# Two attention stages and a mixture of experts on Trainium2: a second buffer for transposed inputs, a reordered second stage, logits copied by VectorE from the output product's bank

## The chip, the cores and the metric

The kernel runs on one core of one Trainium2 chip. The metric is the time of one execution on the device, in microseconds (us). Three runs of the kernel before took 2323.46, 2326.64 and 2326.68 us; the median is 2326.64. Engines: PE is the matmul engine (PEld its weight loads), DVE the vector engine, ACT the scalar engine, POOL GpSimd, SP the engine that issues most DMAs. Each has its own in-order queue; they meet through semaphores.

## The reference

Two layers of cross attention and routed experts over 32 tiles of 128 tokens, width 256, 16 heads of 16:

```
x = x + xattn0(layernorm(x), ctx, ctx, mask)    # biases, mask, scale 1/4
x = x + ffn0(layernorm(x))                      # router over 4 experts, top 2, inner width 1024
x = x + xattn1(layernorm(x), ctx, ctx)          # layernorm of q and k with gamma and beta, scale 1/16
x = x + ffn1(layernorm(x))                      # shared expert, 8 routed ones, top 2, inner width 512

xattn: q = Q @ Wq; k = C @ Wk; v = C @ Wv
       out = softmax(q k^T * scale + mask) v, by head; out @ Wo + bo
router: logits = layernorm(x) @ router_w; probs = softmax(logits); top 2, renormalised
```

All of it is computed in float32.

## The kernel before

`layer` runs, for each layer, the stages `attention`, `router`, `dispatch` (or the shared expert) and `experts`. The change lies in `attention` alone, which runs twice: the first stage (layer 0, `first` is true, some 15 to 350 us) and the second (layer 1, some 1220 to 1670 us). A stage is software-pipelined over 32 tiles by hand: every engine has a body (`body_first`, `body_second`) that lists what it does in iteration i for tiles i-4 to i+4, and `over_range` (L136) runs it for i from -4: unrolled at both ends, in between in a hardware loop of two iterations per turn, p being the parity. Nothing schedules but this order and the semaphores.

For one tile the steps are, on PE: `xn_transpose` (the normalised input to PSUM), `q_product`, `k_product`, `v_product`; in the second stage `k_transpose` and `q_transpose` after the layernorm of q and k; `scores` (16 heads into four banks); `weights_transpose` j = 0 to 3 (four heads each, through the banks PT[0] and PT[1] in turn); `weigh` j (weights times values into bank O); `back_transpose`, `out_transpose`, `out_product` (attention output times Wo, into bank G), `xr_transpose` and `router_product` (the updated x to the router's logits).

ACT copies between PSUM and SBUF: `xnt` (xnT), `kt`, `qt`, `v`, `pt` (the transposed weights), `ao` (aoT), `ot` (oT), `xrt` (routerT), `logits`; it normalises q and k (`qk_normalise`) and does the exps (`exps` j). DVE takes maxima and subtracts them (`maximum`, `subtract`), or in the first stage scales and masks (`scale`), evacuates the queries (`q_evacuate`), takes statistics (`qk_stats` and others), divides (`sums`, `divide`) and adds the output product to x (`update`). POOL takes the inverse roots, the affine part of the layernorms and in the first stage the subtraction of maxima. SP loads the contexts and the last layer's results, writes zeros to the slots and stores x.

What the change touches: xnT has one buffer (L165), so `xnt(t)` waits for `q_done` of tile t-1 (L649). The banks are chosen in L195 to L198: V is the value product's bank, G in the second stage, and L the logits' bank, G in the first stage and PT[1] in the second:

```
V, L = (PT[1], G) if first else (G, PT[1])
```

In the second stage ACT's iteration begins with `logits(i - 5)`, `ot(i - 2)`, `xrt(i - 4)`, `pt(i - 1, 0)`. PE's iteration begins with `weights_transpose` 0 and 1 of tile i-1, both after the scores of tile i.

## Time and profile before

| | |
|---|---|
| median of 3 runs | 2326.64 us (2323.46 to 2326.68) |
| the profiled execution | 2318.74 us, of which span 2316.9 us |
| PE busy | 1916.5 us, 83% of the span |
| PE weight loads busy | 1550.5 us, 67% |
| DVE busy | 1759.5 us, 76% |
| ACT busy | 1412.4 us, 61% |
| POOL busy | 1435.9 us, 62% |
| mean granted clock | 0.941 |

The span runs from the first to the last instruction; the execution's own time has 1.8 us more around it. Shares are averages over stages that have different limits, so a change in one stage is read from that stretch of the trace. The ends of matmuls are modelled. A row's idle time in brackets is that of its engine ahead of the instruction.

### The profile page before, as it was taken

How to read it: one execution, taken by the hardware profiler on the slowest of the kernel's cores; microseconds unless marked ns; L12 is line 12 of the kernel's file. 1: busy time of each engine (PE TensorE's matmuls, PEld its weight loads, DVE VectorE, ACT ScalarE, POOL GpSimd, SP SyncE). 2: the span in 40 equal slices, each digit the busy share in tenths (PEclk: the TensorE clock that was granted, in tenths of full speed). 3: DMA queues.
4: the chain of work that ended last, by engine and by line, in shares of the span. 5: the costliest groups of instructions: out<-in, count | busy, mean ns of one | idle time of the engine just before them, and what ended most of it. 6: DMA issues, size and time to landing. Idle time of an engine off the chain costs nothing. (4 is left out here: it accounts for less than half of the span.)

```text
span 2316.9 us, 50581 instructions
## 1 busy us (share of the span) xinstructions
PE 1916.5 (83%) x14492; PEld 1550.5 (67%) x14492; DVE 1759.5 (76%) x2861; ACT 1412.4 (61%) x2761; POOL 1435.9 (62%) x1712
## 2 busy tenths in 40 slices
PE   6999991089999999999957888888739989999991
PEld 5788870067777777777745666666538878787781
DVE  4777774389999999999954555555355569999994
ACT  3666660078887878888734555555412258888880
POOL 4777763757676776767655555555213338888881
PEclk9999995599999999999978999999869999999996
DMA  6511111210000000000027311111011121111116
GB/s 225 174 55 55 55 45 46 105 25 25 25 25 23 25 25 25 25 25 23 25 57 242 109 62 54 54 62 52 22 48 52 55 41 47 50 50 50 45 48 229
DMA packets 133195, 143.88 MB, mean 62 GB/s; under 512 B 30032, under 2 KB 117968, under 8 KB 133136
## 3 DMA queue, kind: packets, MB, share of 16 engines
q1 hardware_dynamic: 116144, 103.94, 14.9%
q0 software_dynamic: 12768, 35.01, 4.2%
q10 hardware_dynamic: 4224, 4.19, 0.5%
q8 instruction: 30, 0.49, 0.1%
q14 instruction: 29, 0.24, 0.0%
HBM read 77.30 MB, written 57.42 MB: 58 GB/s over the span
## 5 line engine op out<-in xcount | busy, mean ns | idle before, releaser
L54 DVE TENSOR_TENSOR f0r_wu_low<-W,f0r_wu_high 128x1024 fp32r<-128x1024 f32 x134 | 326.4, 2436 | 28.4 <-ACT f0r_wu_high L1410 28.4
L1556 POOL TENSOR_TENSOR f0r_wd_low<-W,f0r_wd_high 128x1024 fp32r<-128x1024 f32 x134 | 322.3, 2405 | 0.0
L1410 ACT CAST f0r_wg_high<-W 128x1024 fp32r x134 | 141.8, 1058 | 129.2 <-PEq L85 103.8
L1555 POOL TENSOR_TENSOR f0r_tock<-eps 128x1 f32<-128x1 f32 x134 | 62.2, 464 | 220.8 <-ACT f0r_wd_high L1410 218.7
L692 ACT COPY a_weightsT<-bank 128x512 f32<-128x512 f32 x256 | 149.1, 596 | 69.4 <-PE bank L874 68.9
L54 DVE TENSOR_TENSOR f0r_wg_low<-W,f0r_wg_high 128x1024 fp32r<-128x1024 f32 x134 | 162.1, 1210 | 13.5 <-ACT f0r_wg_high L1410 13.5
L687 ACT ACTIVATE a_scores<-a_scores 128x512 f32<-128x512 f32 x256 | 162.0, 647 | 14.5 <-POOL a_scores L362 14.1
L1556 POOL TENSOR_TENSOR f1r_wd_low<-W,f1r_wd_high 128x1024 fp32r<-128x1024 f32 x71 | 170.0, 2394 | 0.0
L54 DVE TENSOR_TENSOR f1r_wu_low<-W,f1r_wu_high 128x1024 fp32r<-128x1024 f32 x71 | 160.6, 2262 | 2.6 <-ACT f1r_wu_high L1410 1.2
L362 POOL TENSOR_TENSOR a_scores<-a_scores,a_mx 128x512 f32<-128x512 f32 x128 | 131.7, 1040 | 48.4 <-DVE a_mx L499 48.2
L874 PE MATMUL bank<-ident,a_scores 128*128 128x128 f32 x1024 | 155.4, 282 | 3.2 <-issue 3.2
L1389 ACT ACTIVATE f0r_sg<-bank 128x512 f32<-128x512 f32 x134 | 80.2, 599 | 108.9 <-PE bank L1314 108.9
L1410 ACT CAST f0r_wd_high<-W 128x1024 fp32r x134 | 143.1, 1068 | 0.0
L1410 ACT CAST f0r_wu_high<-W 128x1024 fp32r x134 | 142.0, 1060 | 0.0
L1203 POOL DMA_INDIRECT slots_in<-f1s_xin,m_slot x64 | 61.5, 962 | 128.2 <-DVE f1s_xin L1214 92.7
L874 PEld LDWEIGHTS bank<-ident,a_scores 128*128 128x128 f32 x1024 | 115.3, 145 | 30.9 <-issue 25.8
L1561 POOL DMA_INDIRECT results<-f1r_y,f1r_index x71 | 124.4, 1753 | 12.2 <-issue 8.7
L886 PE MATMUL bank<-a_weightsT,a_vsb 128*32 128x128 f32 x2048 | 103.1, 284 | 30.3 <-ACT a_weightsT L692 29.0
L1561 POOL DMA_INDIRECT results<-f0r_y,f0r_index x67 | 118.2, 1764 | 11.4 <-issue 6.0
L1314 PE MATMUL bank<-f0r_wd_high,f0r_hT_low 128*128 128x256 f32 x536 | 92.6, 295 | 32.9 <-DVE f0r_hT_low L54 32.8
L1304 PE MATMUL bank<-ident,f0r_xin 128*128 128x128 f32 x134 | 26.1, 277 | 99.8 <-DMA f0r_xin<-slots_in 99.8
L1314 PEld LDWEIGHTS bank<-f0r_wd_high,f0r_hT_low 128*128 128x128 f32 x536 | 72.6, 189 | 46.3 <-DVE f0r_hT_low L54 46.3
(297 smaller groups left out, 6004.1 us busy)
## 6 DMA issues: line engine op xcount, KB each, us to landing
slots_in<-zeros SPq DMA_DIRECT2D x64, 258.0 KB, 3.0
W<-L_ffn_w SPq DMA_DIRECT2D x3, 4096.0 KB, 20.6
f1r_xin<-slots_in SPq DMA_DIRECT2D x71, 128.0 KB, 2.2
f0r_xin<-slots_in SPq DMA_DIRECT2D x67, 128.0 KB, 2.0
a_ctxT<-ctx SPq DMA_DIRECT2D x64, 128.0 KB, 2.5
X<-a_xw SPq DMA_DIRECT2D x64, 128.0 KB, 2.0
a_zin<-results SPq DMA_DIRECT2D x32, 256.0 KB, 2.7
W<-results SPq DMA_DIRECT2D x16, 512.0 KB, 10.3
```

Of the source, the lines that this page charges most:

```text
L54: return dve.tensor_tensor(out, whole, high.bitcast(F32), ALU.subtract)
L362: pool.tensor_tensor(s, s, m, ALU.subtract).then_inc(shifted, 1)
L687: act.activation(SM[:, p, j, :], SM[:, p, j, :], ACT.Exp, scale=1.0 if first else D ** -0.5).then_inc(probs, 1)
L692: act.copy(PTs[:, j % 2, :], PT[j % 2][:]).then_inc(pt_copied, 1)
L874: last = pe.transpose(PT[j % 2][:, x * P:(x + 1) * P], SM[:, p, j, x * P:(x + 1) * P], ident[:])
L886: last = pe.matmul(O[x * VROW:(x + 1) * VROW, j * P:(j + 1) * P], vsb[:, p, h, :], PTs[:, j % 2, x * P:(x + 1) * P], start=True, stop=True)
L1314: last = pe.matmul(out, lhs(a, c), w[b][:, c, :], start=start and number == 0 and c == 0, stop=stop and number == 2 and c == chunks - 1)
L1389: act.activation(sg[:, r, :], Gb[r][:], ACT.Silu).then_inc(silu_done, 1)
L1410: act.copy(out, piece(which, u, e)).then_inc(w_high[which], 1)
L1555: pool.tensor_tensor(tock[:, slot:slot + 1], core.eps[:], core.eps[:], ALU.add)
L1556: pool.tensor_tensor(wd[1][:, slot], piece(2, u, e), wd[0][:, slot].bitcast(F32), ALU.subtract).then_inc(w_split[2], 1)
L1561: pool.indirect_dma_start(out=st["z"], out_offset=bass.IndirectOffsetOnAxis(ap=index[:, p:p + 1], axis=0), in_=y[:, p, :], in_offset=None) ...
```

## The change

- xnT gets two buffers; `xnt(t)` waits for the query product of tile t-2, no longer of t-1.
- The logits go to columns 256 on of bank G in both stages (in the first stage they had its columns 0 on), and DVE copies them, between its update and its next operation; ACT's copy is gone. `router_product` takes place right after `out_product`, one iteration later than before in the first stage. Waits on these steps are added: `out_product`, `q_product` or `v_product` and `update` wait for the logits' copies or products.
- In the second stage `weights_transpose(i, p, 0)` moves from the start of the next iteration to between `q_transpose(i + 1)` and `scores(i + 1)`, and its copy `pt(i, 0)` on ACT to between `exps` 2 and 3. `back_transpose` moves ahead of the query and key products, and `ao` on ACT ahead of `v`, `xnt` and `kt`.
- The hardware loops of all engines begin at i = 6 (before: 4, and 6 on PE and ACT in the second stage).

Below, the instructions of the hardware loop of the second stage, in queue order; rows of registers and waits (REGISTER_ALU, ISA) are among them. On PE, from the transposition of the input (`a_xz`) to the scores (`a_kT,a_qT`), before:

```order
L793 MATMUL bank<-ident,a_xz 128x128 x2
L798 MATMUL bank<-a_wq,a_xnT 128x256 x2
L815 ISA
L798 MATMUL bank<-a_wk,a_ctxT 128x256 x2
L893 MATMUL bank<-ident,a_aoT 128x128 x4
L34 REGISTER_ALU
L845 MATMUL bank<-ident,a_qpad 128x128 x4
L856 MATMUL bank<-a_kT,a_qT 128x128 x16
```

and now:

```order
L791 MATMUL bank<-ident,a_xz 128x128 x2
L889 MATMUL bank<-ident,a_aoT 128x128 x4
L796 MATMUL bank<-a_wq,a_xnT 128x256 x2
L813 ISA
L796 MATMUL bank<-a_wk,a_ctxT 128x256 x2
L34 REGISTER_ALU
L843 MATMUL bank<-ident,a_qpad 128x128 x4
L859 REGISTER_ALU
L870 MATMUL bank<-ident,a_scores 128x128 x4
L854 MATMUL bank<-a_kT,a_qT 128x128 x16
```

The back transposes (`a_aoT`) now stand ahead of the query and key products, and four transpositions of weights (`a_scores`) stand between the queries' (`a_qpad`) and the scores. On PE, from the out transpose (`a_osb`) on, over the end of the iteration, before:

```order
L899 MATMUL bank<-ident,a_osb 128x128 x2
L911 REGISTER_ALU
L919 MATMUL bank<-ident,a_xw 128x128 x2
L798 MATMUL bank<-a_rw,a_routerT 128x8 x2
L861 REGISTER_ALU
L874 MATMUL bank<-ident,a_scores 128x128 x4
L861 REGISTER_ALU
L874 MATMUL bank<-ident,a_scores 128x128 x4
L886 MATMUL bank<-a_weightsT,a_vsb 32x128 x4
```

and now:

```order
L895 MATMUL bank<-ident,a_osb 128x128 x2
L917 MATMUL bank<-ident,a_xw 128x128 x2
L859 REGISTER_ALU
L870 MATMUL bank<-ident,a_scores 128x128 x4
L882 MATMUL bank<-a_weightsT,a_vsb 32x128 x4
L859 REGISTER_ALU
L870 MATMUL bank<-ident,a_scores 128x128 x4
L882 MATMUL bank<-a_weightsT,a_vsb 32x128 x4
L905 REGISTER_ALU
L796 MATMUL bank<-a_wo,a_oT 128x256 x2
L796 MATMUL bank<-a_rw,a_routerT 128x8 x2
```

Of the two transpositions of weights ahead of the first weighing (`a_vsb`) one is left, and the router product (`a_rw`) has gone from here to behind the out product (`a_wo`). On ACT, from the value copy or the back transposes' copy to the end of the iteration, before:

```order
L683 COPY a_vsb<-bank 128x16x16
L648 REGISTER_ALU
L34 REGISTER_ALU
L650 COPY a_xnT<-bank 128x256
L673 COPY a_kT<-bank 128x256
L697 COPY a_aoT<-bank 128x512
L678 COPY a_qT<-bank 128x512
L686 REGISTER_ALU
L687 ACTIVATE a_scores<-a_scores 128x512
L686 REGISTER_ALU
L687 ACTIVATE a_scores<-a_scores 128x512
```

and now:

```order
L708 COPY a_aoT<-bank 128x512
L694 COPY a_vsb<-bank 128x16x16
L659 REGISTER_ALU
L661 COPY a_xnT<-bank 128x256
L684 COPY a_kT<-bank 128x256
L689 COPY a_qT<-bank 128x512
L697 REGISTER_ALU
L698 ACTIVATE a_scores<-a_scores 128x512
L34 REGISTER_ALU
L703 COPY a_weightsT<-bank 128x512
L697 REGISTER_ALU
L698 ACTIVATE a_scores<-a_scores 128x512
```

The copy of aoT is ahead of the value copy, a copy of weights (`a_weightsT`) stands between the last two exps; the logits' copy, which began the iteration before (its rows stand behind these), is gone.

The diff, cut to its core:

```diff
-    first, low, high, last = -4, behind + behind % 2, n - 4, n + behind
+    first, low, high, last = -4, behind + 2, n - 4, n + behind
...
-        xnT = sb("xnT", [P, KC, P])
+        xnT = sb("xnT", [P, 2, KC, P])
...
-        V, L = (PT[1], G) if first else (G, PT[1])
+        V = PT[1] if first else G
...
                 dve.wait_ge(op_done, t + 1)
                 wait(dve, xrt_done, t - 1)
                 wait(dve, x_kept[p], 8 * (t - p))
+                wait(dve, lg_done, t - 1)
                 dve.wait_ge(xb_ready, t + 1)
                 dve.tensor_tensor(xw[:, p, :], X[:, t, :], G[:, 0:D], ALU.add).then_inc(x_updated, 1)
+            def logits(t):
+                dve.wait_ge(lg_done, t + 1)
+                dve.wait_ge(op_done, upto(t + 3))
+                dve.tensor_scalar(st["logits"][:, t, :], G[:, D:D + E], 1.0, None, ALU.mult).then_inc(lg_copied, 1)
 
             def new_stats(t, p):
                 wait(dve, n_kept, t - 1)
...
+                if on(i - 4):
+                    logits(i - 4)
+                if on(i - 2):
...
+                if on(i - 4):
+                    logits(i - 4)
                 if on(i):
...
         def _(act):
...
-            def xnt(t):
+            def xnt(t, p):
...
-                wait(act, q_done, t)
-                act.copy(flat(xnT), PT[0][:, 0:D]).then_inc(xnt_copied, 1)
+                wait(act, q_done, t - 1)
+                act.copy(xnT[:, p].rearrange("p c k -> p (c k)"), PT[0][:, 0:D]).then_inc(xnt_copied, 1)
...
-            def logits(t):
-                act.wait_ge(x_loaded[0], 16)
-                act.wait_ge(lg_done, t + 1)
-                act.copy(st["logits"][:, t, :], L[:, 0:E]).then_inc(lg_copied, 1)
...
             def body_first(i, p):
-                if on(i - 4):
-                    logits(i - 4)
                 if on(i - 2):
...
                     exps(i, p, 3)
 
             def body_second(i, p):
-                if on(i - 5):
-                    logits(i - 5)
                 if on(i - 2):
                     ot(i - 2)
                 if on(i - 4):
                     xrt(i - 4)
                 if on(i - 1):
-                    pt(i - 1, 0)
+                    pt(i - 1, 1)
                 if on(i + 1):
                     qk_normalise(i + 1)
-                if on(i - 1):
-                    pt(i - 1, 1)
                 if on(i):
                     exps(i, p, 0)
                 if on(i - 1):
...
                     exps(i, p, 1)
                 if on(i - 1):
                     pt(i - 1, 3)
+                    ao(i - 1)
                 if on(i + 1):
                     v(i + 1, 1 - p)
                 if on(i + 3):
-                    xnt(i + 3)
+                    xnt(i + 3, 1 - p)
                 if on(i + 1):
                     kt(i + 1)
-                if on(i - 1):
-                    ao(i - 1)
-                if on(i + 1):
                     qt(i + 1)
                 if on(i):
                     exps(i, p, 2)
-                if on(i):
+                    pt(i, 0)
                     exps(i, p, 3)
-            over_range(act, nt, 4 if first else 6, body_first if first else body_second)
+            over_range(act, nt, 4, body_first if first else body_second)
 
         @block.tensor
         def _(pe):
...
-            def q_product(t):
+            def q_product(t, p):
...
-                    wait(pe, lg_copied, t - 4)
+                    wait(pe, lg_copied, t - 5)
...
-                        last = project(G[:, m * P:(m + 1) * P], lambda c: wq[:, c, m * P:(m + 1) * P], lambda c: xnT[:, c, :])
+                        last = project(G[:, m * P:(m + 1) * P], lambda c: wq[:, c, m * P:(m + 1) * P], lambda c: xnT[:, p, c, :])
...
-                    last = project(G[:, 0:D], lambda c: xnT[:, c, :], lambda c: wq[:, c, :])
+                    last = project(G[:, 0:D], lambda c: xnT[:, p, c, :], lambda c: wq[:, c, :])
...
+                    wait(pe, lg_copied, t - 4)
...
             def q_transpose(t):
...
-                wait(pe, lg_copied, t - 5)
...
-                    if not first:
-                        wait(pe, lg_copied, t - 3)
...
             def out_product(t):
...
+                wait(pe, x_updated, t)
+                wait(pe, lg_copied, t - 2)
...
             def router_product(t):
...
+                pe.wait_ge(x_updated, upto(t + 2))
...
-                    pe.wait_ge(x_updated, upto(t + 2))
+                    pe.wait_ge(kt_ready, upto(t + 6))
...
-                    pe.wait_ge(qt_ready, upto(t + 6))
-                project(L[:, 0:E], lambda c: xrT[:, c, :], lambda c: rw[:, c, :]).then_inc(lg_done, 1)
+                    pe.wait_ge(qk_norm, upto(t + 6, 2))
+                project(G[:, D:D + E], lambda c: xrT[:, c, :], lambda c: rw[:, c, :]).then_inc(lg_done, 1)
...
                     back_transpose(i - 1)
                 if on(i - 2):
                     out_product(i - 2)
+                if on(i - 4):
+                    router_product(i - 4)
                 if on(i + 1):
                     scores(i + 1)
                 if on(i - 1):
                     out_transpose(i - 1)
-                if on(i - 3):
-                    router_product(i - 3)
 
             def body_second(i, p):
                 q = 1 - p
...
                 if isinstance(i, int) and i == -2:
                     pe.wait_ge(prepared, 1)
                 if on(i - 1):
-                    weights_transpose(i - 1, q, 0)
                     weights_transpose(i - 1, q, 1)
-                if on(i - 1):
                     weigh(i - 1, q, 0)
                     weights_transpose(i - 1, q, 2)
                     weigh(i - 1, q, 1)
                 if on(i - 2):
                     out_product(i - 2)
+                if on(i - 4):
+                    router_product(i - 4)
                 if on(i - 1):
                     weights_transpose(i - 1, q, 3)
                     weigh(i - 1, q, 2)
...
                     k_transpose(i + 1)
                 if on(i + 3):
                     xn_transpose(i + 3, q)
-                if on(i + 2):
-                    q_product(i + 2)
-                    k_product(i + 2, p, 8 * (i + 2) - 8 * p + 16)
                 if on(i - 1):
                     back_transpose(i - 1)
+                if on(i + 2):
+                    q_product(i + 2, p)
+                    k_product(i + 2, p, 8 * (i + 2) - 8 * p + 16)
                 if on(i + 1):
                     q_transpose(i + 1)
+                if on(i):
+                    weights_transpose(i, p, 0)
+                if on(i + 1):
                     scores(i + 1)
                 if on(i - 1):
                     out_transpose(i - 1)
                 if on(i - 3):
                     xr_transpose(i - 3, q)
-                if on(i - 4):
-                    router_product(i - 4)
             pe.wait_ge(w_loaded, 48)
-            over_range(pe, nt, 4 if first else 6, body_first if first else body_second)
+            over_range(pe, nt, 4, body_first if first else body_second)
 
 
 class Moe:
```

## Rows read from the trace of the kernel before

In a timeline a row has the start and the duration in us, the engine, the line, the operation, what it writes and reads, shapes, how many instructions, and in brackets the idle time ahead of it with what ended it.

**Rows 1.** Busy time by stretch: us, then PE, PEld, DVE, ACT, POOL busy (instructions), PEclk, DMA share, GB/s
```profile
200.00:300.00 100.00, 98.65 (x1190) 81.43 (x1190) 79.11 (x171) 68.70 (x161) 76.54 (x131) 1.00 0.16 53
...
1420.00:1520.00 100.00, 84.00 (x859) 60.77 (x857) 58.62 (x139) 58.27 (x136) 57.71 (x133) 1.00 0.17 55
```

**Rows 2.** Timeline, PE: starts of three tiles' scores, first attention stage
```profile
205.11 1.17 PE L856 MATMUL bank<-a_kT,a_qT 32*128 32x128 f32 x32
...
215.28 1.17 PE L856 MATMUL bank<-a_kT,a_qT 32*128 32x128 f32 x32
...
225.03 1.17 PE L856 MATMUL bank<-a_kT,a_qT 32*128 32x128 f32 x32
```

**Rows 3.** Timeline, PE: starts of three tiles' scores, second attention stage
```profile
1308.34 1.17 PE L856 MATMUL bank<-a_kT,a_qT 32*128 32x128 f32 x32 [0.67 <-ACT a_qT L678]
...
1457.97 1.17 PE L856 MATMUL bank<-a_kT,a_qT 32*128 32x128 f32 x32 [0.67 <-ACT a_qT L678]
...
1607.57 1.17 PE L856 MATMUL bank<-a_kT,a_qT 32*128 32x128 f32 x32 [0.67 <-ACT a_qT L678]
```

**Rows 4.** View of waits, second stage, 1320 to 1620: total, times, longest
```profile
PE bank L886 <- ACT a_weightsT L692: 19.9, 56, 0.6
```

**Rows 5.** Timeline of one tile, second stage, by engine
```profile
1459.08 0.44 PE L899 MATMUL bank<-ident,a_osb 128*128 128x128 f32 x2
...
1459.46 0.53 PEld L798 LDWEIGHTS bank<-a_rw,a_routerT 128*128 128x128 f32 x4
...
1460.26 0.17 ACT L716 COPY m_logits<-bank 128x8 f32 x1 [1.29 <-PE bank L798]
...
1460.63 0.38 ACT L711 COPY a_routerT<-bank 128x256 f32<-128x256 f32 x1
...
1461.55 0.43 PE L886 MATMUL bank<-a_weightsT,a_vsb 128*32 128x128 f32 x8 [0.35 <-ACT a_weightsT L692]
...
1463.12 1.13 PE L798 MATMUL bank<-a_wo,a_oT 128*128 128x256 f32 x4
...
1465.36 0.43 PE L886 MATMUL bank<-a_weightsT,a_vsb 128*32 128x128 f32 x8 [0.32 <-ACT a_weightsT L692]
...
1465.72 1.13 PE L798 MATMUL bank<-a_wv,a_ctxT 128*128 128x256 f32 x4
...
1467.37 0.73 PEld L798 LDWEIGHTS bank<-a_wq,a_xnT 128*128 128x128 f32 x4 [0.33 <-issue]
...
1467.40 1.10 PE L798 MATMUL bank<-a_wq,a_xnT 128*128 128x256 f32 x4
...
1468.34 1.03 PE L798 MATMUL bank<-a_wk,a_ctxT 128*128 128x256 f32 x4
...
1468.60 0.37 ACT L650 COPY a_xnT<-bank 128x256 f32<-128x256 f32 x1 [1.34 <-PE bank L798]
...
1469.58 0.76 DVE L477 BATCH_NORM_STATS2 a_qkst<-bank 128x6 f32<-128x256 f32 x2 [2.37 <-PE bank L798]
...
1469.79 0.66 PE L893 MATMUL bank<-ident,a_aoT 128*128 128x128 f32 x4 [0.42 <-ACT a_aoT L697]
...
1470.91 0.58 ACT L678 COPY a_qT<-bank 128x512 f32<-128x512 f32 x1 [1.18 <-PE bank L845]
...
1471.40 0.41 DVE L516 TENSOR_TENSOR a_osb<-bank,a_rsum 128x256 f32<-128x256 f32 x1
```

**Rows 6.** Timeline, DVE: reciprocal of 16 columns of a bank, first stage
```profile
204.35 0.26 DVE L511 RECIPROCAL a_rsum<-bank 128x16 f32<-128x16 f32 x1 [1.39 <-PE bank L893]
```

**Rows 7.** Timeline, ACT: normalisation of q and k, second stage
```profile
1475.05 0.86 ACT L666 ACTIVATE a_qkn<-bank,a_qkrs 128x256 f32<-128x256 f32 x2
```

**Rows 8.** Timeline, DVE and PE, first stage: scaling, query evacuation, key product
```profile
217.13 1.29 DVE L489 SCALAR_TENSOR_TENSOR a_scores<-bank,a_mask 128x512 f32<-128x512 f32 x2
...
219.03 0.88 DVE L467 SCALAR_TENSOR_TENSOR a_qT<-bank,a_half,a_bq_half 128x256 f32<-128x256 f32 x2
...
220.60 0.97 PEld L798 LDWEIGHTS bank<-a_ctxT,a_wk 128*128 128x128 f32 x8
```

4 lines of the change are left out of this document (2 added, 2 removed).

## The prediction

> **What bounds the kernel now.** I read the busy time by stretch first. In the first attention stage PE is busy 98.65 of 100 us, in the second only 84.00, and no other engine there is above 58.7 [rows 1]. So the second stage has a chain of waits through several engines, and the first has a full PE. Next I took the starts of one group per tile, the scores: in the first stage they lie 10.17 and 9.75 us apart in turn [rows 2] (the loop holds two tiles, so 0.42 us go to its branch); in the second there are 22 intervals between 1308.34 and 1607.57, 13.60 each [rows 3]; 32 tiles have 31 intervals, so 9 are outside. PE's 16% idle is 2.2 us of such a tile. The view of waits puts 19.9 us in 300, 0.9 a tile, before the weighing matmuls, on ACT [rows 4]; the tile's rows show the rest: 0.67 before the scores, 0.42 before the back transposes, on ACT too [rows 3, 5]. That is 2.0 of the 2.2. The timeline of one tile says why [rows 5]. ACT copies weights' transpositions, xnT, kT, aoT, qT in a fixed order, and two copies wait for late things. xnT waits 1.34 us for the whole next query product, since it has one buffer; aoT stands behind it, so the back transposes start at 1469.79, 0.42 late. qT is copied after the last PE work ahead of the scores, so PE idles through the 0.58 us of the copy. A tile later ACT starts its logits copy at 1460.26 only, when the router product is done, and oT, routerT and the weights' first copy queue behind it; the first weighing waits 0.35.
>
> **The change, with t = 0 at the start of the scores, second stage.** PE's total work is unchanged: 32 times the same matmuls. No DMA is added; SP's loads, zero fills and stores keep their order, and POOL's queue too, so they only move with the semaphores they follow. ACT loses its logits copy of 0.17 us; DVE gains one. No row shows a DVE copy of that size; ACT's 0.17 [rows 5] and DVE's reciprocal of 16 columns from a bank, 0.26 [rows 6], bound it, and I take 0.2, in between.
>
> *Out transpose.* It needs the division. DVE runs from the key product's start (1468.34) through the statistics (1469.58) to the division's end (1471.81), 3.47 us [rows 5]. What is left between the key product and the scores is now the product's own 0.94 (as from query to key product, 1467.40 to 1468.34), query transposes to the copy 0.63 (eight transposes took 1.12 from 1469.79 to the copy at 1470.91: half, and the tail of the matmul ahead), the copy 0.58 and 0.06 to the scores: 2.21 us [rows 5]. The back transposes have gone from there, the early weights' transposition (also some 0.57) lies under the copy. So DVE's division ends 1.26 after the scores start, and the out transpose starts at 1.3 rather than 1.11 (1457.97 to 1459.08) [rows 3, 5]. This is the stall that is late next.
>
> *To the first weighing.* ACT is done with the exps at about 1.6: before, at 1.0 (its idle time ahead of the logits copy begins at 1458.97), plus 0.6 for the early weights' copy. So it is free. Out transpose ends 1.74, oT starts 1.85, routerT 0.27 later (logits at 1460.26, 0.10 for it, then oT, and routerT at 1460.63), done 2.5: weighing starts 2.56, against 3.58 before (1461.55) [rows 5]. PE has filled 1.3 to 2.4 with out transpose, x transpose and one weights' transposition.
>
> *To the out product.* Weighing (0.36, from 1465.36 to 1465.72) and a transposition of four (0.56) make 0.92, so the second weighing starts 3.5 and ends its loads 3.86. ACT copies piece 1 at 2.5, from about 3.0 normalises q and k (0.86), ready 3.83 [rows 7]. The out product waits for that: 3.9, before it was 5.15 (1463.12) [rows 5]. Here ACT is just in time.
>
> *To the scores.* From out product to last weighing 2.24 us (1463.12 to 1465.36), plus 0.53, the router product's loads (1459.46), now between them: 6.67 [rows 5]. Then 0.36 to the value product, 7.03. Value to query product took 1.68 with 0.33 of waiting for the value copy; now the back transposes (0.57) fill that wait: 1.35, 0.10 as matmuls start behind their loads, and 0.57 put the query product at 9.05, the key product at 9.99 and the scores at 12.20 [rows 5]. aoT is copied at about 7.2 to 7.8, before the back transposes at 8.5, so that wait is gone, and with two buffers xnT waits for nothing recent.
>
> *Logits on DVE.* They stand behind the update, whose operand is done at 3.9 + 1.13. The router product ends about 5.4, logits by 5.65, and the remaining maxima and subtractions end by 7.6; DVE then stood idle for 2.37 us before, until the statistics' products were there, and covers them [rows 5]. The next value product waits for the logits, at 7.03: 1.3 us to spare. SP's store and its next loads hang on the update, which is earlier than before.
>
> *The loop's branch.* In the first stage a full PE pays 0.42 every second tile [rows 2]. In the second it hid in stalls; with PE nearly full I charge half of 0.42 to each tile: 12.41. (Bounds 0 and 0.42.)
>
> The gain is 13.60 - 12.41 = 1.19 for 22 tiles, 26.2 us. The other 9 intervals, where the pipe fills and drains or is unrolled, have fewer of the waits: half, 0.6 each, 5.4 us (0 to 1.2 each). First stage: router product and scores swap, same sum; one loop turn less, 0.4 us gained. DVE's query evacuation ends at 219.91 and the key product that needs it starts at 220.60 [rows 8], so DVE's new 0.2 fits in 0.69. The scores finish 0.53 later (router ahead), but DVE came to them 0.68 after their end (215.28 + 1.17 to 217.13) [rows 2, 8]. Extra semaphore waits on PE: unrolled and looped tiles have run at the same 9.75 between branches, so I put them at nothing; cover is PE's full queue, and should 0.1 us a tile show in both stages it costs 6 us. Router, expert and final stages are not touched. **Sum: 26.2 + 5.4 + 0.4 = 32.0 us.** The profiled execution took 2318.74 (span 2316.9 and 1.8 around it), so 2286.7 on its scale; it ran 7.9 below the median 2326.64, and I forecast against that median: 2294.6.
>
> **Rivals.**
> *Small gain (0.17).* The logits and three products now share bank G, and each guard is a semaphore for the whole bank. If router product, logits and update run 1.3 us later than worked out, or ACT reaches the normalisation later (it is only just in time), each tenth goes straight into the PE loop. For it: the second stage is a ring of four engines and my spare times are worked out, not seen. Against: the nearest of the spare times, 1.3 us for the logits, is six times the copy. Gain 0.2 to 0.7 a tile: 5 to 20 us, time 2307 to 2322.
> The Trainium skill (PSUM — Partial Sum Buffer, "PSUM bank collisions raise a hardware error") says that a different address in the same bank and quadrant still collides and has to be guarded; it speaks against this move of the logits, which no wait would tie to the out product in another bank. Were the guards to cost what the logits' place in ACT's queue costs now (0.74 us from the out transpose's end, 1459.52, to the logits copy, 1460.26), the sum would lose 0.7 us a tile, some 22 of the 32.
> *All stalls go (0.07).* Nothing like the out transpose's 0.2 or the branch remains; all 2.2 idle us a tile come back: 48 us and up to 10 from the other intervals. Time 2269 to 2282. Against: the copy of qT still ends the queries' way.
> *PE is less full than it looks (0.02).* Matmul ends are modelled; weight loads are busy only 60.8 of 100 us in the second stage against 81.4 in the first, full one [rows 1]. If 81.4 were reachable, a tile would take 13.60 x 60.8 / 81.4 = 10.2 us, a gain of 3.4: 75 us over 22 tiles, time 2240 to 2252. Against: of the 12.2 us worked out above at most 0.9 are waits, and the projections outlast their loads (0.94 from one to the next, of which 0.73 are loads) [rows 5]. The Trainium skill (Trainium Kernel Development and Optimization, opening note on reading a trace) holds that matmul busy is a bad measure of nearness to the limit and weight-load busy a good one; by it the gain would be this one.
> *Nothing moves (0.03).* The ring is held by what was not moved: DVE's statistics, POOL's root, ACT's normalisation, POOL's scaling, key transposes. Against: ACT starts the normalisation without idle time ahead of it [rows 7], straight behind a copy of its own, so DVE's and POOL's part was there earlier.
> *Slower (0.05).* First stage, k_product behind q_evacuate on DVE. If the logits copy stalls DVE for its router product, all of DVE's order moves, and past 0.69 us of delay every tenth costs a PE that is full there 3.2 us over 32 tiles. It undoes the 32 us at 1.7 us of delay a tile; at 1.9 the time is 2333. For it: the copy and three more operations stand in front of the scaling. Against: the router product follows the out product immediately, and DVE idles about 1.4 us a tile for the back transposes [rows 6].
>
> **How the numbers follow.** My forecast (0.66) spans gains of 20 to 45 us: bounds of the branch, of the 9 intervals, of 0.1 us errors at three joints. That is 2282 to 2307. To hold 8 in 10, the range takes in the upper half of the small gain and a little of the full one: 2279 to 2315. A measurement here tells about 0.2%, 4.7 us. Faster by more: 0.66 + 0.07 + 0.02 + nearly all of 0.17, so 0.91; within: 0.04; slower: 0.05.
>
> **What would show it.** Score starts 12.2 and 12.6 us apart in the second stage, 9.75 and 10.17 in the first; PE busy near 92% in the second; the wait before the back transposes gone, that before the scores under 0.2, a wait on the division before the out transposes, none of ACT for the query product. Wrong if the tile stays above 13.2, if PE waits before the value product (the logits guard), or if the first stage's interval grows.

## The result, and the profile after

The changed kernel takes 2266.97 us (median of 4 runs, 2262.39 to 2269.11) against 2326.43 (2323.46 to 2326.68): ratio 0.9745, 95% interval 0.9726 to 0.9763. The forecast of 2294.6 had the direction right and the size wrong, and its range ended at 2279. The profiled executions took 2269.11 and 2318.74 us, 49.6 apart, against a predicted 32.0.

Busy time by stretch, after (columns as in [rows 1]):

```profile
200.00:300.00 100.00, 100.00 (x1223) 85.39 (x1222) 81.78 (x186) 69.85 (x156) 78.65 (x135) 1.00 0.16 53
1420.00:1520.00 100.00, 92.07 (x964) 71.85 (x964) 65.61 (x167) 63.85 (x141) 65.17 (x154) 1.00 0.22 71
```

PE went from 84.00 to 92.07 busy in the second stage, as predicted; but also from 98.65 to 100.00 in the first [rows 1], where nothing was expected. The starts of the scores lie 11.81 and 11.97 to 12.03 us apart in turn in the second stage (22 intervals: 261.74 us, 11.90 each, before 299.23, 13.60 each), and 9.69 in the first, where [rows 2] show 9.75 and 10.17. One tile of the second stage, timeline by engine, after:

```profile
1461.02 1.17 PE L854 MATMUL bank<-a_kT,a_qT 32*128 32x128 f32 x32 [0.24 <-ACT a_qT L689]
...
1461.70 0.41 DVE L516 TENSOR_TENSOR a_osb<-bank,a_rsum 128x256 f32<-128x256 f32 x1
...
1462.16 0.44 PE L895 MATMUL bank<-ident,a_osb 128*128 128x128 f32 x2
...
1463.69 0.43 PE L882 MATMUL bank<-a_weightsT,a_vsb 128*32 128x128 f32 x8 [0.43 <-ACT a_routerT L722]
...
1464.99 1.13 PE L796 MATMUL bank<-a_wo,a_oT 128*128 128x256 f32 x4
1465.95 0.51 PE L796 MATMUL bank<-a_rw,a_routerT 128*128 128x8 f32 x4
1466.32 0.64 PE L870 MATMUL bank<-ident,a_scores 128*128 128x128 f32 x4
...
1466.80 0.42 DVE L526 TENSOR_TENSOR a_xw<-X,bank 128x256 f32<-128x256 f32 x1 [1.46 <-PE bank L796]
...
1467.14 0.16 DVE L531 TENSOR_SCALAR m_logits<-bank 128x8 f32 x1
...
1467.63 0.43 PE L882 MATMUL bank<-a_weightsT,a_vsb 128*32 128x128 f32 x8 [0.32 <-ACT a_weightsT L703]
...
1467.98 1.13 PE L796 MATMUL bank<-a_wv,a_ctxT 128*128 128x256 f32 x4
...
1469.17 0.38 PE L791 MATMUL bank<-ident,a_xz 128*128 128x128 f32 x2
1469.39 0.60 PE L889 MATMUL bank<-ident,a_aoT 128*128 128x128 f32 x4
...
1469.59 0.37 ACT L661 COPY a_xnT<-bank 128x256 f32<-128x256 f32 x1
...
1469.83 1.03 PE L796 MATMUL bank<-a_wq,a_xnT 128*128 128x256 f32 x4
...
1470.69 1.03 PE L796 MATMUL bank<-a_wk,a_ctxT 128*128 128x256 f32 x4
...
1472.19 0.59 ACT L689 COPY a_qT<-bank 128x512 f32<-128x512 f32 x1 [1.96 <-PE bank L843]
...
1472.83 0.94 PE L854 MATMUL bank<-a_kT,a_qT 32*128 32x128 f32 x22 [0.24 <-ACT a_qT L689]
```

Against [rows 5]: xnT is copied without waiting for a product, the back transposes have no wait, and the scores wait 0.24 for qT's copy, not 0.67, since the early weights' transposition fills the rest. The logits' copy takes DVE 0.16 us. The waits that are left are in the view of waits (PE, 1320 to 1540, after; total, times, longest):

```profile
PE bank L882 <- ACT a_weightsT L703: 6.1, 19, 0.3
PE bank L882 <- ACT a_routerT L722: 4.3, 10, 0.4
PE bank L854 <- ACT a_qT L689: 4.3, 18, 0.2
PE bank L870 <- issue: 2.7, 9, 0.3
```

One tile of each attention stage is much longer than its neighbours. Timeline, PE, first stage, after, and below it stretches of 4 us with the granted clock third from the end (1.00 is 2.4 GHz, 0.50 the lower level of 1.2 GHz):

```profile
73.61 1.17 PE L854 MATMUL bank<-a_kT,a_qT 32*128 32x128 f32 x32
...
81.97 2.08 PE L796 MATMUL bank<-a_ctxT,a_wk 128*128 128x128 f32 x8 [3.17 <-DMA a_ctxT<-ctx]
...
85.90 1.91 PE L796 MATMUL bank<-a_wv,a_ctxT 128*128 128x256 f32 x4
...
89.38 1.17 PE L854 MATMUL bank<-a_kT,a_qT 32*128 32x128 f32 x32
```

```profile
76.00:80.00 4.00, 2.80 (x33) 1.88 (x31) 3.96 (x8) 2.40 (x5) 2.52 (x4) 1.00 1.10 351
80.00:84.00 4.00, 2.03 (x12) 1.81 (x12) 0.80 (x2) 0.00 (x0) 3.06 (x6) 0.61 0.52 168
84.00:88.00 4.00, 4.00 (x29) 3.12 (x29) 0.00 (x0) 2.17 (x6) 0.00 (x0) 0.54 0.00 0
88.00:92.00 4.00, 4.00 (x57) 3.76 (x56) 2.76 (x10) 2.54 (x7) 2.20 (x6) 1.00 0.10 33
```

This tile took 15.77 us; its like in the trace of before took 11.58. The DMA share is at its full in 76 to 80, and SP's rows show what stands ahead of the context: SP issues the experts' three loads of 4 MB in iterations 1 to 3, and its next small store is held at the issue for 10.93 us, with the context's load behind it:

```profile
64.33 10.93 SPq L253 DMA_DIRECT2D X<-a_xw  x1
75.31 0.59 SPq L241 DMA_DIRECT2D a_ctxT<-ctx  x1
```

The kernel before has the same stall, smaller: its store is held 9.48 us, PE waits 1.57 for the context, and the clock stays at 1.00 in 80 to 84 and in 84 to 88. SP and PE, before:

```profile
64.81 9.48 SPq L253 DMA_DIRECT2D X<-a_xw  x1
...
80.97 1.16 PE L798 MATMUL bank<-a_ctxT,a_wk 128*128 128x128 f32 x8 [1.57 <-DMA a_ctxT<-ctx]
```

Of the 49.5 us between the two spans, the scores of the second stage account for 42.6 (37.5 in the 22 steady intervals, 5.1 in the other 9), everything behind its last scores for 5.3 (3.4 of them ahead of the shared expert), the first stage for 2.4 (5.5 gained in 20 steady intervals, 4.2 lost in the long tile, 1.1 gained elsewhere); between the stages 0.8 was lost.

### The profile page after: what moved, and what is told of

The parts are those of the page before. It is cut to its first block and busy times, and to the rows that moved or that the text cites. A ratio compares the mean times of both kernels' runs of the same rounds, so it can differ in the third digit from the quotient of the medians.

```text
span 2267.4 us, 50475 instructions
## 1 busy us (share of the span) xinstructions
PE 1901.6 (84%) x14492; PEld 1561.2 (69%) x14492; DVE 1757.4 (78%) x2925; ACT 1410.3 (62%) x2697; POOL 1437.6 (63%) x1712
## 5 line engine op out<-in xcount | busy, mean ns | idle before, releaser
L54 DVE TENSOR_TENSOR f0r_wg_low<-W,f0r_wg_high 128x1024 fp32r<-128x1024 f32 x134 | 162.2, 1211 | 13.6 <-ACT f0r_wg_high L1410 13.4
L1561 POOL DMA_INDIRECT results<-f1r_y,f1r_index x71 | 124.5, 1753 | 12.2 <-issue 9.6
L1561 POOL DMA_INDIRECT results<-f0r_y,f0r_index x67 | 118.4, 1768 | 11.2 <-issue 5.3
```

Of the source, the lines that this page charges most:

```text
L54: return dve.tensor_tensor(out, whole, high.bitcast(F32), ALU.subtract)
L1561: pool.indirect_dma_start(out=st["z"], out_offset=bass.IndirectOffsetOnAxis(ap=index[:, p:p + 1], axis=0), in_=y[:, p, :], in_offset=None) ...
```

## The experiments

Each was timed beside the kernel before on the same chip, and the ratio is to that; the times of different runs can come from different chips. "Steady intervals" are the sums of the intervals from scores 8 to 28 in the first stage (20) and from 6 to 28 in the second (22), counted from 0 and read from each trace; they are those of the second stage where nothing else is said. First, both kernels again, unedited.

> The kernel before, unchanged, run again. The two profiled executions lie 49.6 us apart (2318.74 and 2269.11), the medians 59.5. If the profiled execution of before was a low one by chance, its profile here takes 2323 to 2327 us. If a profiled execution of before is always some 8 us short of its timed runs, it takes 2319 again.

Measured: 2320.91 us median of 10 (2317.04 to 2323.66), ratio 0.9993 (0.9983 to 1.0003), the profiled execution 2319.68. So a profiled execution is not always 8 us short: this one is 1.2 below its median, and here it is the unprofiled runs that are lower than the 2323 to 2327 of the first four. Steady intervals 199.3 and 299.15; the long tile of the first stage is 13.28 here, 11.58 in the first trace.

> The changed kernel, unchanged, as the anchor for the variants of this call. Expected 2265 to 2269 us in its runs and its profile, 0.974 to 0.976 of before, with second-stage tiles of 11.81 and 12.03 us, and the same 15.8 and 15.9 us for the one tile per attention stage that falls behind the experts' weights' loads.

Measured: 2264.75, ratio 0.9755 (0.9739 to 0.9772); long tiles 13.79 and 14.85, where the first trace has 15.77 and 15.93. Steady intervals repeat within 0.3 us, the long tiles don't. In the first stage they run from 11.1 to 15.8 over the traces whose experts' loads are whole, with the first stage changed (11.2 to 15.8) as without (11.1 to 15.6): the 4.2 us between the two first traces lie within that scatter and aren't shown to be the change's. In the second stage the four traces whose steady tile is 13.4 or 13.6 us (*before*, *before_again*, *router_inside*, *logits_alone*) have none that stands out, and the faster ones have one of 13.5 to 17.3, so there a faster tile meets the loads.

**The parts undone one at a time, in the changed kernel.** xnT with one buffer:

```diff
-                wait(act, q_done, t - 1)
+                wait(act, q_done, t)
-                act.copy(xnT[:, p].rearrange(...
+                act.copy(xnT[:, 0].rearrange(...
...
```

> xnT back to one buffer, all else as changed. Theory: the buffer gives nothing by itself now, because the query product ends some 1.0 us before the early weights' transposition, in time for the copies of xnT (0.37) and kT (0.38): tiles of 11.8 and 12.0 us as now, time within 3 us of the changed kernel. Rival: the buffer is what frees ACT; then the copy of kT comes late, the tile grows by 0.3 us or more and the time by 10 us or more.

Measured: 2264.24, ratio 0.9751 (0.9734 to 0.9767), steady intervals 261.55, as the theory had it: here the buffer is worth nothing. With the back transposes and aoT's copy back behind the two products:

```diff
...
-                if on(i - 1):
-                    back_transpose(i - 1)
                 if on(i + 2):
                     q_product(i + 2, p)
                     k_product(i + 2, p, 8 * (i + 2) - 8 * p + 16)
+                if on(i - 1):
+                    back_transpose(i - 1)
```

> Back transposes behind the query and key products again, their copy on ACT behind that of kT, all else as changed. Theory: the wait of 0.33 us for the value copy before the query product is back, nothing else: the tile grows by 0.3 us, the time by 8 to 11 us. Rival: since the back transposes now also stand between the key product and the scores, the late division no longer holds the out transpose and the tile grows by less than 0.15 us (under 5 us in all).

Measured: 2270.93, ratio 0.9776 (0.976 to 0.9792), steady intervals 266.09, 0.20 a tile: between the two expectations. With the early weights' transposition undone:

```diff
...
+                    weights_transpose(i - 1, q, 0)
                     weights_transpose(i - 1, q, 1)
...
-                if on(i):
-                    weights_transpose(i, p, 0)
```

> The first transposition of weights and its copy back to the start of the next iteration, all else as changed. Theory: moving it under the copy of qT is the largest part of the gain; without it PE idles some 0.67 us before the scores again and the first weighing waits for one more copy on ACT: the tile grows by 0.6 to 0.8 us, the time by 17 to 25 us. Rival: a tile of the changed kernel is full, but the wait before the scores merely replaces the others (division, weighing): growth under 0.4 us, time under 12 us.

Measured: 2286.07, ratio 0.9844 (0.9827 to 0.986), steady intervals 279.60, 0.81 a tile. As the theory had it. With the logits on ACT and in their old bank, and the loops' start as before:

```diff
-            V = PT[1] if first else G
+            V, L = (PT[1], G) if first else (G, PT[1])
...
+                if on(i - 5):
+                    logits(i - 5)
...
```

> Everything of the change except the logits: they stay in PT[1] (second stage) and are copied by ACT at the start of the iteration, the router product stays last, loops begin as before. Theory: ACT again waits for the router product before it copies oT and routerT, so the first weighing starts some 0.5 us later; the second-stage tile is 0.4 to 0.6 us above the changed kernel's 11.9, and the first stage has its 10.17 and 9.75 back, 5 to 6 us: together 15 to 20 us. Rival: the logits' move is worth nothing in the second stage (the exps' end holds ACT anyway): tile within 0.1 us of 11.9, time 5 to 7 us above.

Measured: 2280.35, ratio 0.9821 (0.9805 to 0.9837). The whole is about as expected, but not where. Second stage 266.46, only 0.21 a tile, and the first stage back at 9.75 and 10.17, 199.2 for 193.7. A long tile of 17.31 us is among the rest.

**The parts alone, in the kernel before.** The undone parts come to 1.22 a tile, all together to 1.70. Only the early transposition:

```diff
...
-                    weights_transpose(i - 1, q, 0)
                     weights_transpose(i - 1, q, 1)
...
                 if on(i + 1):
                     q_transpose(i + 1)
+                if on(i):
+                    weights_transpose(i, p, 0)
+                if on(i + 1):
                     scores(i + 1)
```

> The kernel before with only the early weights' transposition and its copy on ACT (between the exps 2 and 3). Undoing it in the changed kernel cost 0.81 us a tile. Theory of gains that add up (the piece is worth the same by itself): second-stage tile 12.8 (intervals 6 to 28 from 299.2 to about 281), the whole about 2301. Rival (the parts need one another: ACT's logits copy still holds the next copies and aoT stands behind xnT, so PE's new lead ends in the other waits): 13.1 to 13.4 a tile, 288 to 295, the whole 2306 to 2316. First stage unchanged in both at 9.75 and 10.17.

Measured: 2302.14, ratio 0.9914 (0.9899 to 0.9928), steady intervals 285.84: 0.61 a tile, between the two. Two buffers and the back transposes' move:

```diff
...
+                if on(i - 1):
+                    back_transpose(i - 1)
                 if on(i + 2):
-                    q_product(i + 2)
+                    q_product(i + 2, p)
                     k_product(i + 2, p, 8 * (i + 2) - 8 * p + 16)
-                if on(i - 1):
-                    back_transpose(i - 1)
```

> The kernel before with two buffers for xnT and the back transposes and aoT's copy moved ahead, alone. Undoing the move in the changed kernel cost 0.20 us a tile, undoing the buffer nothing. Theory of gains that add up: 13.4 a tile (intervals 6 to 28 about 295), the whole about 2315. Rival (here the move is worth more than in the changed kernel, the 0.42 us wait ahead of the back transposes and the 0.33 ahead of the query product both go): 12.9 to 13.1, 284 to 288, the whole 2304 to 2308. First stage unchanged.

Measured: 2299.12, ratio 0.9902 (0.9888 to 0.9916), steady intervals 279.82: 0.88 a tile, four times what undoing it had cost. The rival's mechanism, and more than it gave. So something else in the changed kernel does the same work. The first suspect is the logits' move (with two buffers, the other two parts undone):

> The changed kernel with the early transposition and the back transposes' move both undone: logits on DVE in bank G, xnT's two buffers (worth nothing by one_buffer) and the loops' start are all that is left of the change. So far, in the second stage by tile (intervals 6 to 28 by 22): none 13.60, piece 12.99, back 12.72, piece and back 12.11, logits and back 12.71, logits and piece 12.10, all three 11.90. Theory (the logits' move and the back transposes' move take away the same wait, ACT's lateness that reaches the copy of aoT): alone it is worth 0.2 to 0.9 as the back move is, 12.7 to 13.4 a tile, 280 to 295. Rival (without the early transposition it brings nothing, as beside the back move, where it brought 0.01): 13.5 to 13.6, 297 to 299. First stage 9.69 in both. The whole by the theory 2293 to 2308, by the rival 2311 to 2316.

Measured: 2289.33, ratio 0.9869 (0.9851 to 0.9887), steady intervals 282.37: 0.77 a tile, inside the theory's range (the whole is 4 us below its own), which seemed to confirm the suspect. But the trace shows ACT copying xnT with no idle time ahead of it, which is the buffer's doing; so the buffer was tried alone, and the logits without it.

```diff
-        xnT = sb("xnT", [P, KC, P])
+        xnT = sb("xnT", [P, 2, KC, P])
...
```

> The kernel before with two buffers for xnT and nothing else. Theory (the logits-only kernel gained by its buffer: ACT no longer waits 1.34 us for the next query product, aoT is copied earlier, the 0.42 us wait ahead of the back transposes goes, and the division with it): 12.7 to 13.0 a tile, intervals 6 to 28 of 280 to 286, first stage as before (9.75 and 10.17), the whole 2299 to 2306. Rival (the logits' place in ACT's queue made that gain): 13.5 to 13.6, 297 to 299, the whole within 3 us of 2321.

Measured: 2303.63, ratio 0.9908 (0.9891 to 0.9924), steady intervals 285.77: 0.61 a tile, as the theory had it.

> The logits' move and the loops' start alone, with one buffer for xnT, the early transposition and the back transposes' move undone. Theory: second-stage tile within 0.2 of before, 13.4 to 13.6, intervals 6 to 28 of 295 to 299; first stage 9.69, the whole 2310 to 2316 by the first stage alone. Rival: 12.8 to 12.9 as with the buffer, 282 to 284, the whole 2290 to 2296.

Measured: 2306.56, ratio 0.9918 (0.9901 to 0.9934), steady intervals 295.16 and 193.7: 0.18 a tile, and the first stage's 5.5 us; the whole is 3 us below the theory's range, the tiles are in it. The suspect was the wrong one. The view of waits (PE, 1320 to 1540) of the buffer alone:

```profile
PE bank L886 <- ACT a_weightsT L692: 15.4, 43, 0.6
PE bank L856 <- ACT a_qT L678: 11.5, 17, 0.7
```

and of the logits alone:

```profile
PE bank L885 <- ACT a_weightsT L703: 14.5, 42, 0.5
PE bank L857 <- ACT a_qT L689: 10.8, 16, 0.7
PE bank L892 <- ACT a_aoT L708: 6.3, 16, 0.4
```

The wait for aoT is in the second and not in the first. Last, buffer and early transposition together:

> The kernel before with two buffers and the early transposition, logits on ACT in their own bank, back transposes where they were. Theory (buffer and back transposes' move take away one and the same wait; the early transposition adds 0.6 to 0.8): 12.1 to 12.3 a tile, 266 to 271, the whole 2280 to 2287. Rival (without the logits' or the back transposes' move the wait for aoT stays, as in only_piece): 12.8 to 13.0, 282 to 286, 2295 to 2302.

Measured: 2288.18, ratio 0.9848 (0.9831 to 0.9864), steady intervals 272.50: 1.21 a tile, the sum of 0.61 and 0.61, a little short of the theory. All in one table, us a tile (steady intervals by 22):

| parts in the kernel | tile |
|---|---|
| none | 13.60 |
| logits | 13.42 |
| buffer; or early transposition | 12.99 |
| buffer, logits | 12.83 |
| buffer, back transposes | 12.72 |
| buffer, back transposes, logits | 12.71 |
| buffer, early transposition | 12.39 |
| buffer, early transposition, back transposes | 12.11 |
| buffer, early transposition, logits | 12.10 |
| early transposition, back transposes, logits | 11.89 |
| all | 11.90 |

**The first stage's vanished branch.** The router product moved behind the out transpose again, in the first stage of the changed kernel:

```diff
-                if on(i - 4):
-                    router_product(i - 4)
                 if on(i + 1):
                     scores(i + 1)
                 if on(i - 1):
                     out_transpose(i - 1)
+                if on(i - 4):
+                    router_product(i - 4)
```

> First stage only: the router product behind the out transpose again, at the end of the iteration, but still a tile later and without the wait for the newest update. Theory: the 0.42 us that the loop's branch cost every second tile came from PE's sequencer being held at the end of the iteration by the router product's wait for DVE's update, so that nothing was queued over the branch; without that wait the tiles stay at 9.69. Rival: it is the place of the router product, not its wait: 10.1 and 9.7 in turn come back, 5 us.

Measured: 2289.34, ratio 0.9867 (0.9847 to 0.9886); intervals of 10.45 and 10.96. The difference between odd and even tiles is back (0.51), but they are 0.70 and 0.79 longer than before the change, for another reason. Timeline, PE and ACT, this kernel:

```profile
206.05 0.51 PE L796 MATMUL bank<-a_rw,a_routerT 128*128 128x4 f32 x4
...
206.59 0.37 ACT L722 COPY a_routerT<-bank 128x256 f32<-128x256 f32 x1 [2.75 <-PE bank L796]
...
207.11 1.06 PE L870 MATMUL bank<-ident,a_scores 128*128 128x128 f32 x8 [0.55 <-ACT a_routerT L722]
```

ACT's copy of routerT, which now waits 2.8 us for the product of the tile ahead, comes late itself. So it doesn't settle the question. A cleaner edit is one swap in the kernel before, with the product between scores and out transpose:

```diff
                 if on(i + 1):
                     scores(i + 1)
+                if on(i - 3):
+                    router_product(i - 3)
                 if on(i - 1):
                     out_transpose(i - 1)
-                if on(i - 3):
-                    router_product(i - 3)
```

> The kernel before, with one swap in the first attention stage alone: router_product(i - 3) between the scores and the out transpose, so that the iteration ends with the out transpose (as in the changed kernel) and not with the router product. Logits, ACT, DVE and all waits are those of before. Theory (the 0.42 us of the loop's branch shows in a full PE only because the router product's four short matmuls are the last ones ahead of it): the first stage's intervals go from 9.75 and 10.17 to 9.70 to 9.75 each, intervals 8 to 28 from 199.2 to about 194, the whole 4 to 8 us faster than before (2312 to 2317). Rival (the logits on DVE are what took it away, not the place): 9.75 and 10.17 as before, time within 2 us of it. Second stage as before in both, 13.60.

Measured: 2323.64, ratio 1.001 (1.0 to 1.002), intervals of 10.18 and 9.92, 201.0 for 20: neither expectation held for the intervals, and the theory's missed by more (194); the time is within the rival's 2 us. The last row of the iteration is not what counts alone. And the changed kernel with the first stage's logits copied by ACT, the product ahead of the scores:

```diff
...
-                if on(i - 4):
-                    logits(i - 4)
...
+            def logits(t):
+                act.wait_ge(lg_done, t + 1)
+                act.wait_ge(x_updated, upto(t + 3))
+                act.copy(st["logits"][:, t, :], G[:, D:D + E]).then_inc(lg_copied, 1)
...
```

> The changed kernel, but in the first stage ACT copies the logits again, at the start of its iteration and one iteration later (tile i-5), from the columns 256 on of bank G, with waits that keep ACT and DVE out of the bank at once; the router product stays ahead of the scores. Second stage untouched. Theory (the product's place ahead of the scores decides the branch's cost, not the engine of the copy): first-stage intervals 9.69 each as in the changed kernel, 193.7 for 8 to 28, the whole within 2 us of 2265. Rival (the copy on DVE decides, for ACT's start of an iteration then waits again): 9.75 and 10.1 or more, 198 to 202, the whole 2270 to 2274.

Measured: 2262.68, ratio 0.9749 (0.9733 to 0.9765), intervals of 9.69 and 9.78, 194.7: 4.5 of the 5.5 us stay without DVE's copy, nearly as the theory had it.

**Beyond the change.** The experts' weights loaded in halves, over six iterations in place of three:

```diff
-                if isinstance(i, int) and 1 <= i <= 3:
-                    load_experts(core, moe, sp, i - 1)
+                if isinstance(i, int) and 0 <= i <= 5:
+                    load_experts(core, moe, sp, i)
...
```

> The changed kernel with the experts' weights (three loads of 4 MB at iterations 1 to 3 of each attention stage) loaded in six halves at iterations 0 to 5. Theory: the one long tile of each stage (11.3 to 15.9 us) comes from context loads queued behind them, and PE's clock falls in the wait; with halves the DMA queues never run 12 MB behind, and both stages gain 2 to 6 us each: 4 to 10 us less than the changed kernel. Rival: bandwidth alone decides, the same bytes in the same tiles: within 2 us.

Measured: 2256.64 (2255.02 to 2257.60), ratio 0.9718 (0.9702 to 0.9735), the fastest of all and 8.1 below the changed kernel's 2264.75, as the theory had it (by the two ratios, 0.9718 and 0.9755, 8.6). The long tiles are gone, and the store is held for 0.50 us; timeline, PE and SP:

```profile
65.53 0.50 SPq L253 DMA_DIRECT2D X<-a_xw  x1
...
74.47 1.17 PE L854 MATMUL bank<-a_kT,a_qT 32*128 32x128 f32 x32
...
84.16 1.17 PE L854 MATMUL bank<-a_kT,a_qT 32*128 32x128 f32 x32
```

On top of that, the value product ahead of the last weighing, to fill its 0.32 us of waiting:

```diff
                     weigh(i - 1, q, 2)
-                    weigh(i - 1, q, 3)
                 if on(i + 1):
                     v_product(i + 1, q)
+                if on(i - 1):
+                    weigh(i - 1, q, 3)
+                if on(i + 1):
                     k_transpose(i + 1)
```

> The changed kernel with the experts' weights loaded in six halves (2256.6 us by itself) and, in the second stage, the value product ahead of the last weighing, so that PE has work while ACT copies the last weights' transposition (0.32 us of waiting a tile). Theory (the tile is the sum of PE's work and its few waits): the wait goes, 0.2 to 0.3 us a tile, tiles 11.5 to 11.8, intervals 6 to 28 some 4 to 7 us shorter than 261.7, the whole 2249 to 2253. Rival (back transposes get later: the last weighing ends 1.0 us later, and with it division, aoT and its copy, so the wait only moves to the back transposes or the out transpose): within 1.5 us of 2256.6 or slower.

Measured: 2257.98, ratio 0.9728 (0.9714 to 0.9742), steady intervals 266.20 for 261.72, 0.20 a tile worse. The whole is only 1.3 us longer than without the edit, with intervals that overlap: what follows the last scores is 4.5 us shorter in this trace, and why was not looked into. Timeline, PE and ACT, this kernel:

```profile
1442.84 1.10 PE L796 MATMUL bank<-a_wv,a_ctxT 128*128 128x256 f32 x4
1443.87 0.43 PE L882 MATMUL bank<-a_weightsT,a_vsb 128*32 128x128 f32 x8
1444.23 0.44 PE L837 MATMUL bank<-ident,a_qkn 128*128 128x128 f32 x2
1444.37 0.59 ACT L708 COPY a_aoT<-bank 128x512 f32<-128x512 f32 x1 [1.26 <-PE bank L882]
1444.50 0.38 PE L791 MATMUL bank<-ident,a_xz 128*128 128x128 f32 x2
1445.01 0.65 PE L889 MATMUL bank<-ident,a_aoT 128*128 128x128 f32 x4
```

The wait ahead of the weighing is gone. But from the input transposes to the back transposes there are now 0.51 us where the changed kernel's tile has 0.22 (1469.17 to 1469.39): aoT's copy, which follows the last weighing, ends only at 1444.96, just ahead of the back transposes. The wait moved, as the rival had it.

## Why the prediction was wrong in size

The step that failed is the adding up of the tile after the change: 12.20 us and 0.21 for the branch, where 11.81 and 0.09 were measured. Two further terms failed: the first stage's 0.4, and everything behind the last scores, which was put at nothing.

- **What bounds it** was right: a ring of waits through ACT in the second stage, with the wait for aoT standing behind xnT's one buffer. *only_buffer* shows that: with the second buffer alone the wait for aoT leaves the trace, and 0.61 us a tile with it. The buffer and the back transposes' move are two ways to the same end: the move adds 0.27 to 0.28 beside the buffer (12.99 to 12.72, 12.39 to 12.11), and with move, early transposition and logits in place the buffer adds nothing.
- **The tile's walk** gave 12.20, and 11.81 was measured. Leg by leg, predicted and measured: scores to out transpose 1.3, 1.14; to the first weighing 1.26, 1.53; to the out product 1.34, 1.30; to the last weighing 2.77, 2.64; to the value product 0.36, 0.35; to the query product 2.02, 1.85; to the key product 0.94, 0.86; to the scores 2.21, 2.14. Seven legs were too long, by 0.66 together, and one too short by 0.27. Half of the 0.66 are pitches of PE, that is, times from the start of one group to the next. I took them from rows beside a wait: 0.94 from query to key product, and again from the key product on [rows 5], measured 0.86 and 0.87; and the back transposes 0.57 and 0.10, where 0.44 was measured (1469.39 to 1469.83). The full first stage of before had the right ones, 0.86 for four such matmuls and 0.44 for four transposes:

```profile
213.02 1.03 PE L798 MATMUL bank<-a_wv,a_ctxT 128*128 128x256 f32 x4
213.88 0.60 PE L893 MATMUL bank<-ident,a_aoT 128*128 128x128 f32 x4
214.32 1.03 PE L798 MATMUL bank<-a_wo,a_oT 128*128 128x256 f32 x4
```

  In *back_late*, *only_piece* and *only_buffer*, where a gap stands ahead of the query product, its pitch is 0.94; in *only_back*, with none, 0.87. The router product was charged with its loads' 0.53, but the next group starts 0.37 behind it (1465.95 to 1466.32). And the out transpose had no wait for the division: DVE's run from the key product's start to the division's end took 3.23, not 3.47, so the division ended 1.09 after the scores' start, not 1.26. The leg that was too short is the first weighing's: it waits 0.43 for ACT, behind routerT's copy.
- **The signs.** Met: PE is 92.07 busy, the wait before the back transposes is gone, and the query product waits for nothing of ACT's. Not met: the tiles are 11.8 and 12.0, not 12.2 and 12.6; the wait ahead of the scores is 0.24, not under 0.2; no wait on the division is seen; the first stage did not keep its 9.75 and 10.17.
- **The branch** was charged 0.21 a tile and costs 0.09: every other tile is 0.17 to 0.21 longer, not 0.42. Walk and branch make 0.39 and 0.12, together 0.51 a tile, and by 22 tiles 11.2 of the 17.6 us missed in the profiled pair.
- **The first stage** was to gain 0.4 and gained 5.5 in its steady intervals: the step "router product and scores swap, same sum" failed. In every kernel with the product behind the scores, whether at the iteration's end or not, odd and even tiles differ by 0.26 to 0.51 us; with it ahead of them by 0.00 to 0.10, whether DVE or ACT copies the logits. So the place goes with the difference, and the copying engine is ruled out for all but 1.0 us. That the place alone decides is not quite shown: the one kernel that differs from the changed one by it only, *router_behind*, has ACT's lateness besides, and no run moves the product ahead of the scores in the kernel before. Why the branch costs nothing there stays open.
- **Other 9 intervals** of the second stage: 5.4 predicted, 5.1 measured. That they agree is partly luck: a long tile is among them (15.93 for 13.03) which wasn't foreseen, as nothing was said of what an earlier demand for contexts meets. **Behind the last scores** 5.3 us were gained, for which there was no term; the repeats show it too (671.2 and 670.2 us from the last scores to the end in the two traces of before, 665.9 and 666.4 in those of the changed kernel).
- **The logits on DVE** fitted as argued: 0.16 us (0.2 taken), and no PE row waits for them. They are worth 0.18 a tile alone. The Trainium skill (PSUM — Partial Sum Buffer, "PSUM bank collisions raise a hardware error") holds that accesses of two engines to one bank and quadrant have to be guarded even at different addresses. The guards are in this kernel, and the view of waits shows no PE wait on the logits' copy, so the 0.7 us a tile of that rival were not paid.
- **Rivals.** "All stalls go" gave 2269 to 2282 and was nearest in size, but not in its way: waits of 0.43, 0.32 and 0.24 are still there. "PE is less full than it looks" was right in that the rows' pitch was loose, but by some 0.3 us a tile, and the tile gained 1.70, not 3.4. The Trainium skill (Trainium Kernel Development and Optimization, opening note on reading a trace) would read room from the weight loads. At 92.07 matmul busy they are at 71.85 in the second stage, and in the first, where PE shows no wait, at 85.39, so by that reading some room is left; half of the 3.4 us that it gave came. No wait of the "small gain" or "slower" kind appeared.
- Of the rest of the distance, the profiled pair's 49.6 to the medians' 59.5: the kernel before was profiled 7.7 below its median, and the after's profiled execution is the slowest of its four, with both long tiles near their longest. Beside the kernel before on another chip the changed one measured 57.0 less (*after_again*: 2264.75 for 2321.7). How much of the rest the long tiles explain wasn't settled.

## What to carry to other kernels

When a part of a chain that waits becomes a part that doesn't, take its pitch from the rows of a stage where the engine never waits, not from the rows beside the stalls. The walk's errors of 0.01 to 0.17 us in each of seven legs, half of them from such pitches, less what one leg had too little, came to 8.6 of the 17.6 us missed. Before crediting a part, try it alone as well as undone; a buffer and a reordering were worth 0.61 and 0.88 (the second with the buffer in it) in the kernel before, but nothing and 0.20 when undone in the changed one. And look at what else goes through a loop's DMA queue, the more so when a change lets the loop run faster: three loads of 4 MB cost two tiles some 8 us, and issuing them in halves over twice as many iterations gave it back.

## What the runs showed of the hardware

- After PE had waited 3.17 us for a context, the granted clock was 0.61 and then 0.54 (0.50 is the lower level of 1.2 GHz) in two stretches of 4 us, and 1.00 in the third. After a wait of 1.57 us at the same place in the kernel before it stayed 1.00. From the key product to the scores PE took 7.41 us (81.97 to 89.38) where an undisturbed tile of the same kernel takes 4.65, and no row of these 7.41 has a wait: beside the wait of 3.17 the lower clock cost 2.76.
- A turn of the hardware loop cost PE 0.42 us in the first stage of before, 0.26 in *router_inside*, 0.17 to 0.21 in the second stage of the changed kernel and nothing that can be seen in its first.
- The four matmuls of a query product (128x256, float32) took 0.86 us to the key product where PE had no gap ahead of them, and 0.94 behind a gap; four back transposes took 0.44, and 0.49 behind a wait. An out product of the same shapes, between other neighbours, took 0.96 in the same tile without a gap (1464.99 to 1465.95), so a row's pitch is that of its place.
- A small store on SP's queue was held for 10.93 us at its issue behind three loads of 4 MB (9.48 in the kernel before), and for 0.50 with the same bytes in halves.
